# Sequential attention scan: values, turned rows, logits, tanh and first normalisation moved within a block, comparison read from PSUM

### What does this kernel compute?

```python
def step(buf, q_i):                       # 1984 dependent steps, window W = 64, batch 4, D = 256
    ki = concatenate([buf, zeros], axis=1)
    scores = einsum('bwd,d->bw', q_i[:, None, :] * ki, w2_w) + w2_b[0]
    alpha = softmax(scores, axis=1)
    v_i = einsum('bwd,bw->bd', ki, alpha)
    return concatenate([buf[:, 1:, :], v_i[:, None, :]], axis=1), v_i
_, vs = scan(step, feature[:, :W, :], feature @ wq_w + wq_b)
v_local = concatenate([feature[:, :W, :], vs])
y = layer_norm(tanh(v_local) * feature + feature, g, b)
x1 = layernorm(feature + y)
# then routing logits x1 @ wg, a top-2 mixture of 8 experts (H = 1024), and a last layernorm
```

### What does the change do?

- `values(n)` (both halves) leaves the second and third sweep of the next block and stands at the end of its own block, after `flag_sum` and `first_const`; it is done again in each pass of the `While`.
- `turn_rows(n - 3)` moves from behind `first_const` to just behind `turn_coefs`.
- `logits` moves from the fourth sweep to the second; `tanh` on ScalarE from the fifth to the second, `logits_out` to the third.
- The first normalisation `norm_y` moves from ScalarE to VectorE (subtract, multiply), and its `nmean` on GpSimd goes. The statistics of `y` move to the first sweep and `ln_y(n - 1)` to the fifth. The affine part and the residual on GpSimd come one block earlier, at its end.
- The comparison forms the difference from PSUM (`ps_nb1 * rz - X`) and no longer waits for the write of `R`.
- `ps_flag` and `ps_old1n` change places between two banks.

```diff
-        ps_flag = ps_misc[0:1, 448:449]
+        ps_flag = ps_z[0:1, W + E:W + E + 1]
-        ps_old1n = ps_z[:, 0:S]
+        ps_old1n = ps_misc[:, 416:416 + S]
...
             def old1_scores(nb, q, c):
                 pe.wait_ge(apart_ready, nb)
-                if row(nb, 4):
-                    pe.wait_ge(lg_kept, nb - 2)
...
                     if k == 1:
                         if prep:
                             prep_window(n, 1 - p)
-                        hold(pe, "pe", th_done, n - 1)
-                        values(n - 1, 1 - p, 0)
-                    if k == 2:
-                        if prep:
-                            prep_shift(n)
-                        values(n - 1, 1 - p, 1)
-                    if k == 3:
-                        if prep:
-                            prep_old0(n, 1 - p, 1 - p)
                         if row(n, 4):
                             logits(n - 4)
+                    if k == 2 and prep:
+                        prep_shift(n)
+                    if k == 3 and prep:
+                        prep_old0(n, 1 - p, 1 - p)
...
+            def next_start(n, p, prep, c):
                 if prep:
                     old1_scores(n, 1 - p, c + 1)
                 else:
...
                 flag_sum(c)
                 if prep:
                     first_const()
+                hold(pe, "pe", th_done, n)
+                values(n, p, 0)
+                values(n, p, 1)
...
                 turn_coefs(p, pe.snap(extra) + (n - 2) * FIXED + FIXED + 1)
                 if row(n, 3):
-                    if prep:
-                        pe.wait_ge(r1_ready, c + 1)
                     turn_rows(n - 3)
+                next_start(n, p, prep, c)
                 pe.reg_mov(left, PAIRS)
                 load_flag(c)
                 with pe.While(lambda: pe.snap(more) >= 1):
...
+            def norm_y(m):                       # VectorE
+                v.wait_ge(ln_rs[0], m + 1)
+                if not isinstance(m, int) or m > 0:
+                    v.wait_ge(z_done, m)
+                v.tensor_scalar(tn[:], y[:], mv[:, 0, 0:1], rstd[:, 0:1], ALU.subtract, ALU.mult).then_inc(tn_done, 1)
...
-            def compare(t_last, c, p):
-                v.wait_ge(x_done, t_last)
-                v.tensor_tensor(dif[:], X[0][:, 0:W], R[p][:, 0:W], ALU.subtract).then_inc(dif_ready, 1)
+            def compare(c, p):
+                v.scalar_tensor_tensor(dif[:], ps_nb1[:, 0:W], rz, X[0][:, 0:W], ALU.mult, ALU.subtract
+                                       ).then_inc(dif_ready, 1)
...
                     if k == 0:
                         v.tensor_copy(Asb[:, AB:ALEN], ps_nb0[:, 0:GX + 1]).then_inc(b_kept, 1)
                         if row(n, 2):
-                            ln_y(n - 2)
+                            ln_stats(n - 2, 0, y)
...
                     if k == 3 and row(n, 2):
-                        ln_stats(n - 2, 0, y)
-                    if k == 4 and prep:
-                        prep_old0(n, 1 - p)
+                        norm_y(n - 2)
+                    if k == 4:
+                        if prep:
+                            prep_old0(n, 1 - p)
+                        ln_y(n - 1)
```

More of the change, by code:

```diff
@@ L170, in build @@
         rstd = sb("rstd", [P, 2])
-        nmean = sb("nmean", [P, 2])
+        nmean = sb("nmean", [P, 1])
         LG = sb("LG", [P, NT, E])
@@ L220, in build @@
         ct_psum, ct_ready, c_saved = sem("ct_psum"), sem("ct_ready"), sem("c_saved")
-        ln_st, ln_ag, ln_ve, ln_rs, ln_nm = ([sem(f"{s}{i}") for i in range(2)]
-                                             for s in ("ln_st", "ln_ag", "ln_ve", "ln_rs", "ln_nm"))
+        ln_st, ln_ag, ln_ve, ln_rs = ([sem(f"{s}{i}") for i in range(2)] for s in ("ln_st", "ln_ag", "ln_ve", "ln_rs"))
+        ln_nm = sem("ln_nm")
         v_done, th_done, y_done, tn_done, tg_done, tb_done, z_done = (
@@ L373, in inv_std @@
                 pool.tensor_tensor(rstd[:, i:i + 1], vare[:, i:i + 1], const("neg_half"), ALU.pow).then_inc(ln_rs[i], 1)
-                hold(pool, "pool", ln_rs[i], m + 1)
-                pool.tensor_scalar(nmean[:, i:i + 1], mv[:, i, 0:1], rstd[:, i:i + 1], -1.0, ALU.mult, ALU.mult
-                                   ).then_inc(ln_nm[i], 1)
+                if i == 1:
+                    hold(pool, "pool", ln_rs[1], m + 1)
+                    pool.tensor_scalar(nmean[:], mv[:, 1, 0:1], rstd[:, 1:2], -1.0, ALU.mult, ALU.mult
+                                       ).then_inc(ln_nm, 1)
             def ln_affine(m):
@@ L405, in scan_block @@
             def scan_block(n, p):
-                if row(n, 3):
-                    ln_affine(n - 3)
-                    ln_residual(n - 3, row(n, 4))
+                if row(n, 2):
+                    inv_std(0, n - 2)
                 if scanned(n + 1):
@@ L412, in scan_block @@
                     inv_std(1, n - 3)
+                if scanned(n + 2):
+                    fetch_s0(n + 2, p)
                 if row(n, 2):
[L414 to L417, removed]
+                    ln_affine(n - 2)
                 if row(n, 3):
                     keep_x1(n - 3)
+                if row(n, 2):
+                    ln_residual(n - 2, row(n, 3))
             pool.wait_ge(ld_init, 16 * 5)
@@ L723, in sweeps @@
                         prep_const(n, 1 - p)
-            def scan_block(n, p):
-                prep = scanned(n + 1)
-                sweeps(n, p, prep)
-                c = checks(pe, n, extra)
-                turn_coefs(p, pe.snap(extra) + (n - 2) * FIXED + FIXED + 1)
+            def next_start(n, p, prep, c):
                 if prep:
@@ L737, in scan_block @@
                     first_const()
+                hold(pe, "pe", th_done, n)
+                values(n, p, 0)
+                values(n, p, 1)
+            def scan_block(n, p):
+                prep = scanned(n + 1)
+                sweeps(n, p, prep)
+                c = checks(pe, n, extra)
+                turn_coefs(p, pe.snap(extra) + (n - 2) * FIXED + FIXED + 1)
                 if row(n, 3):
-                    if prep:
-                        pe.wait_ge(r1_ready, c + 1)
                     turn_rows(n - 3)
+                next_start(n, p, prep, c)
                 pe.reg_mov(left, PAIRS)
@@ L794, in _ @@
             first_const()
+            pe.wait_ge(th_done, 1)
+            values(1, 1, 0)
+            values(1, 1, 1)
             for n in range(2, 4):
@@ L803, in _ @@
             for n in range(NT, NT + 4):
[L804 to L807, removed]
                 if row(n, 4):
@@ L914, in _, with tanh @@
                         ACT.Identity, bias=bias0[:, b:b + 1]).then_inc(s0_ready, 1)
-            def tanh(m):
-                act.wait_ge(v_done, m * 2 + 2)
+            def tanh(m, c):
+                act.wait_ge(v_done, c * 2 + 2)
                 if not isinstance(m, int) or m > 0:
@@ L921, in tanh @@
                 act.activation(th[:], ps_v, ACT.Tanh).then_inc(th_done, 1)
[L923 to L927, removed]
             def norm_x1(m):
-                act.wait_ge(ln_nm[1], m + 1)
+                act.wait_ge(ln_nm, m + 1)
                 if not isinstance(m, int) or m > 0:
@@ L933, in norm_x1 @@
                     act.wait_ge(x1T_psum, m)
-                act.activation(x1s[:], z[:], ACT.Identity, bias=nmean[:, 1:2], scale=rstd[:, 1:2]).then_inc(x1_done, 1)
+                act.activation(x1s[:], z[:], ACT.Identity, bias=nmean[:], scale=rstd[:, 1:2]).then_inc(x1_done, 1)
             def rows_out(m):
@@ L984, in scan_block @@
                             rows_out(n - 4)
-                    if k == 2 and prep:
-                        prep_zero(n, 1 - p)
+                    if k == 1:
+                        tanh(n - 1, checks(act, n, extra))
+                    if k == 2:
+                        if prep:
+                            prep_zero(n, 1 - p)
+                        if row(n, 4):
+                            logits_out(n - 4)
                     if k == 3 and prep:
                         prep_old0(n)
[L989 to L996, removed]
+                    if k == 4 and row(n, 3):
+                        norm_x1(n - 3)
                 if prep:
@@ L1014, in _ @@
             act.sem_inc(lg_kept, 1)
-            tanh(0)
+            tanh(0, 0)
             prep_zero(1, 0)
@@ L1030, in _ @@
                 if row(n, 1):
-                    tanh(n - 1)
+                    tanh(n - 1, checks(act, n, extra))
+                if row(n, 4):
+                    logits_out(n - 4)
                 if row(n, 3):
                     norm_x1(n - 3)
[L1034 to L1037, removed]
             act.wait_ge(route, ROUTE_GAP)
@@ L1208, in scan_block @@
                     if k == 3 and row(n, 2):
-                        ln_stats(n - 2, 0, y)
-                    if k == 4 and prep:
-                        prep_old0(n, 1 - p)
+                        norm_y(n - 2)
+                    if k == 4:
```

(10 more changed lines are left out.)

### What does the profiler show before the change?

One profiled execution on the slowest core, in us unless ns is written; L12 is line 12 of the kernel. 1 busy time (PEld: TensorE's weight loads), 2 busy tenths in 40 slices (PEclk: granted clock), 3 DMA queues, 4 the chain that ended last, 5 costly groups with the idle time before them and its releaser, 6 DMA issues.

```text
span 2358.1 us, 39958 instructions
## 1 busy us (share of the span) xinstructions
PE 1911.9 (81%) x11923; PEld 1593.8 (68%) x11923; DVE 1051.9 (45%) x3152; ACT 663.1 (28%) x1567; POOL 743.3 (32%) x1234
## 2 busy tenths in 40 slices
PE   5688889989989989989994879999999999994000
PEld 5577777777777777777772558788887888883000
DVE  2233333333333333333334955545455545454665
ACT  2422222222222222222221024343434444341000
POOL 1122233333333333333332052222222213203776
PEclk9866767667667666676675889999999999997555
DMA  5400000000000000000000011221212212104444
GB/s 127 134 2 10 0 9 9 9 9 0 9 9 9 9 9 0 9 9 9 9 9 10 0 45 43 82 74 46 81 46 81 72 54 74 52 27 129 132 132 125
DMA packets 81657, 100.40 MB, mean 43 GB/s; under 512 B 16985, under 2 KB 71074, under 8 KB 81442
## 3 DMA queue, kind: packets, MB, share of 16 engines
q1 hardware_dynamic: 69282, 65.75, 8.9%
q0 software_dynamic: 12288, 33.57, 5.0%
HBM read 65.74 MB, written 33.56 MB: 42 GB/s over the span
## 4 chain that ended last, share of the span: by engine, by line
PE 71%; issue 10%; DVE 8%; POOL 8%; ACT 2%; DMA 1%; ACTq 0%; POOLq 0%; SPq 0%; DVEq 0%
PE bank L506 69%; POOL wbuf L484 4%; DVE h_low L1380 1%; DVE dif L1148 1%; ACT h_high L1060 1%; PE bank L575 1%; DVE Ct L1152 1%; DVE w_low L1368 1%; POOL Dn L403 1%; PE bank L849 1%; DVE R L1143 1%; ACT arena L911 1%; POOL shift_b L401 1%; POOL col L399 1%; DVE col L1150 0%
## 5 line engine op out<-in xcount | busy, mean ns | idle before, releaser
L506 PE MATMUL bank<-w_both,h_high 128*128 128x512 f32 x1024 | 367.0, 402 | 26.0 <-DVE h_low L1380 13.8
L1065 ACT ACTIVATE arena<-bank,b1T 128x512 f32<-128x512 f32 x256 | 176.5, 689 | 541.6 <-PE bank L506 541.0
L1380 DVE TENSOR_TENSOR h_low<-arena,h_high 128x512 fp32r<-128x512 f32 x256 | 196.3, 778 | 234.1 <-ACT h_high L1060 234.1
L459 POOL DMA_INDIRECT stage<-x_rows,slot_token x128 | 137.9, 1077 | 510.3 <-PE bank L849 359.7
L506 PE MATMUL bank<-w_both,h_low 128*128 128x256 f32 x1024 | 286.2, 280 | 0.0
L967 ACT ACTIVATE Ein<-bank,col 128x128 f32<-128x128 f32 x322 | 118.2, 367 | 544.9 <-DVE col L1139 524.7
L506 PE MATMUL bank<-X,Ein 128*128 128x132 f32 (+1 forms) x1140 | 256.1, 356 | 1.5 <-DVE X L1143 1.3
L1139 DVE RECIPROCAL col<-bank 128x1 f32<-128x1 f32 x384 | 64.5, 168 | 425.0 <-PE bank L506 420.8
L506 PEld LDWEIGHTS bank<-w_both,h_high 128*128 128x128 f32 x1024 | 193.6, 189 | 76.4 <-DVE h_low L1380 18.6
L506 PEld LDWEIGHTS bank<-X,Ein 128*128 128x128 f32 x1140 | 213.0, 256 | 37.6 <-issue 34.7
L506 PE MATMUL bank<-R,Eold 128*128 128x132 f32 x744 | 202.7, 405 | 33.1 <-issue 32.2
(11 more groups left out here) (174 smaller groups left out, 3100.7 us busy)
## 6 DMA issues: line engine op xcount, KB each, us to landing
wbuf<-in_L_ffn_w SPq DMA_DIRECT2D x16, 1024.0 KB, 8.2
expert_out<-orow SPq DMA_DIRECT2D x32, 512.0 KB, 2.9
stage<-in_L_attn_feature SPq DMA_DIRECT2D x64, 128.0 KB, 2.5
x_rows<-xs SPq DMA_DIRECT2D x16, 512.0 KB
out<-stage SPq DMA_DIRECT2D x64, 128.0 KB, 2.6
xs<-x_rows SPq DMA_DIRECT2D x8, 512.0 KB, 8.2
stage<-x_rows,slot_token POOLq DMA_INDIRECT x128, 2.9
wbuf<-expert_out,slot_get POOLq DMA_INDIRECT x128, 2.9
```

Of the source, the lines that this page charges most:

```text
L459: pool.indirect_dma_start(stage[j % 2][:, t, :], None, x1d, bass.IndirectOffsetOnAxis(ap=slot_token[:, n:n + 1], axis=0), bounds_check=NT ...
L506: return pe.matmul(o, l, r, start=start, stop=stop, **kw)
L1065: act.activation(h_raw[:, m, :], ps_h[m % len(ps_h)][:], ACT.Relu, bias=b1T[:, bass.ds(e, 1), m:m + 1].rearrange("p o m -> p (o m)")).then ...
L1380: v.tensor_tensor(h_low[:, m, :], h_raw[:, m, :], h_high[:, m, :].bitcast(F32), ALU.subtract).then_inc(h_ready, 1)
```

### How fast was the old version?

| what | value |
|---|---|
| median of 3 runs | 2357.19 us (2356.31 to 2358.26) |
| profiled execution, its own time | 2359.86 us |
| its span | 2358.1 us |
| mean granted TensorE clock | 0.781 |
| TensorE matmul busy | 1911.9 us (81%) |
| VectorE, ScalarE, GpSimd busy | 1051.9, 663.1, 743.3 us (45%, 28%, 32%) |
| chain that ended last | PE 71%, issue 10%, DVE 8%, POOL 8% |

### Faster or slower?

The edit saved 7.2% of the run time.

The changed kernel takes 2190.26 us (median of 4 runs, 2175.96 to 2266.93; a fifth took 2219.66) against 2356.75 us for the kernel before in the same runs, or 167 us less: a ratio of 0.9278, with a 95% interval of 0.9229 to 0.9327. That is outside the forecast range of 2270 to 2356 us, on the fast side, and over four times the forecast gain of 37 us. The profiled execution was the longest of the runs, 2266.93 us with a span of 2265.0 us at a mean granted clock of 0.830 where the others had 0.859 to 0.884, so the ratio leaves it out and its rows show the effect smaller than the median does.

What follows compares the result with a forecast made beforehand. TensorE was taken to bound the scan. A saving of 0.65 us a block, 40 us, less 5 us for the extra passes, gave 35 us and a forecast of 2320 us, between 2270 and 2356.

Steps and rivals of the forecast that it cites:

- The clock: the step that failed: At the end of a block the clock goes from 1.00 to 0.50; a shorter hole may let more blocks stay high.
- The saving at an equal clock: At the end of each block, hidden transposes, issue time and a shorter comparison were to save 0.65 us, 40 us in all.
- hidden transposes: Transposes of rows, 0.63 us at the low clock, moved into TensorE's 0.74 us wait for the coefficients: 0.45 us hidden.
- The 5 us for values done again in extra passes: The 6 extra passes do both halves of the values once more, costing about 5 us in all.
- Moving the values is close to neutral: Values leave the sweeps and return in full behind the constants, where TensorE waits for nothing; with the logits, close to neutral.
- The difference takes half when it is read from PSUM: The 0.70 us difference delaying the coefficients' copy was expected to take half that from PSUM, saving 0.1 us on average.
- 0.1 us of the issue time hides under the values: Of 0.47 us of issue ahead of the next first sweep, 0.1 us should pass under the queued values.
- VectorE has more to do in the first and fifth sweep, which may cost a few microseconds: In the first and fifth sweep VectorE gets more work, which may cost a few microseconds.
- The way to a slower kernel: Thinner middle sweeps and longer VectorE work keep the clock low longer; one more microsecond a block gives 2385 us; chance 0.12.

### Why the direction was right and the size far off

**The main cause.** The kernel is 7.2% faster (2190.26 against 2356.75 us) because TensorE keeps its 2.4 GHz clock across the turn from one block to the next in many blocks, where before it fell to 1.2 GHz. Two moves bring this about together: the transposes of the finished rows, put into the wait for the turned coefficients, and the values, put behind the constants ahead of the next first sweep. With these two moves alone the kernel took 2162 us (ratio 0.916); with the first alone 2401 us (1.028), slower than before; with the rest of the change but not the first move 2328 us (0.997), and with the rest but not the second 2301 us (0.988). Two transposes that compute nothing, added to the old kernel in the same wait, gave 2155 us (0.927), and the same two transposes in the middle of the block 2399 us (1.021). That pair shows that the clock is the mechanism, and not the order of useful work: with the useless transposes in the wait TensorE was busy for 1663 us in place of 1912, though it had 124 matmuls more. The kernel before had no block at full clock from end to end, the kernel after had 30 of 61 in its profile; such a block takes 13.3 or 13.8 us, one at the low clock 20.5 or 20.9.

**The clock: the step that failed.** The prediction had the fall of the clock, from 1.00 just before the idle time to 0.50 just after it, and said that a shorter hole may keep it up. It then left the clock out of the sum and let it only widen the range, by 50 us. By the next paragraph an equal clock accounts for about 14 us of the gain; what remains, about 150 of 167 us, is put down to the clock. A bound stood in the rows: all matmuls of a low-clock block cost 20.2 us of TensorE's time against about 13.4 to 14.2 in the blocks where the clock was mostly up, so a block can differ by 6 to 7 us, and twenty blocks changed in this way are worth 120 us or more. The Trainium skill, in "TensorE: Matmul & The Clock Gate", section "HAM oscillation — how this bites in real kernels", describes a loop in which a wait in each iteration puts the clock down again, so that every iteration starts slow. The waits of that loop, for DMA, are given there as about 3 to 5 us. Here the clock fell with much shorter ones: in the kernel before TensorE waits 0.74 us for VectorE and up to 1.18 us for issue, and no idle stretch near a fall was longer.

**The saving at an equal clock: also wrong, and smaller than forecast.** The prediction summed 0.65 us a block: 0.45 from hidden transposes, 0.1 from a shorter comparison and 0.1 from hidden issue time. A block at the low clock went from 21.15 to 20.92 us, 0.23 us, when compared with one of its own kind (every second block has about 0.4 us more idle time). At the full clock, where the kernel before has no blocks, those of the old kernel with the two useless transposes stand for it, since these lie wholly in the wait: 13.53 and 14.03 us against 13.33 and 13.79 us, 0.20 and 0.24 us. Over 61 blocks that makes about 14 us. The term that was most in error is the hidden transposes. They did fill the wait, but in their old place they had already covered issue time ahead of the next first sweep. When they alone were moved, TensorE's idle time there grew, at the low clock, from 0.47 to 0.84 us, and the block went from 21.15 to 21.09 us: 0.06 us and not 0.45. The 5 us for values done again in extra passes did not show: what of the scan lies outside the 61 blocks took 51.6 us before and 51.3 us after.

**"Moving the values is close to neutral": right for a block to within 0.4 us, wrong for the kernel.** With the values back in the sweeps a block takes 0.2 to 0.4 us less at the full clock and 0.2 us more at the low one. But that kernel took 2301 us, 111 us more, with 16 blocks at full clock. Its stretch ahead of the next first sweep holds less work, yet a useless copy of the values in that place made it 2416 us, so that the empty stretch is the reason is not shown. Moving the transposes out of that stretch, without the values to take their place, cost the old kernel 55 us.

**"The difference takes half when it is read from PSUM": the duration about right, the reason not.** It went from 0.70 to 0.28 us. Yet with the old comparison, on SBUF, the kernel with only the two moves shows 233 ns for it on average, against 526 in the kernel before. And with the old comparison put back alone in the changed kernel, blocks took as long as with the new one at either level, so its term of 0.1 us was nothing. What made it long before was GpSimd: by the timeline the difference ran from 826.78 us for 0.70 us, and a product of two SBUF operands on GpSimd from 826.67 us for 0.73 us. Groups of VectorE's instructions, first the kernel before, then after, then with the two moves alone:

```profile
L1148 DVE TENSOR_TENSOR dif<-X,R 128x64 f32<-128x64 f32 x68 | 35.8, 526 | 2.3
L1123 DVE SCALAR_TENSOR_TENSOR y<-th,xs 128x256 f32<-128x256 f32 x64 | 27.3, 427 | 3.5 <-ACT tn L927 2.7 <-DVE flag L1163 0.8
```

```profile
L1106 DVE SCALAR_TENSOR_TENSOR y<-th,xs 128x256 f32<-128x256 f32 x64 | 41.9, 655 | 13.0 <-ACT th L913 12.9
L1136 DVE SCALAR_TENSOR_TENSOR dif<-bank,col,X 128x64 f32<-128x64 f32 x68 | 18.7, 275 | 0.0
```

```profile
L1147 DVE TENSOR_TENSOR dif<-X,R 128x64 f32<-128x64 f32 x68 | 15.8, 233 | 2.3
```

The change moved the affine part on GpSimd beside another operation of VectorE that reads two operands from SBUF: `y` went from 427 to 655 ns. The Trainium skill, in "SBUF — State Buffer", section "SBUF: two separate sides", has VectorE with two SBUF inputs and a GpSimd operation that reads SBUF take turns on a shared pair of ports; these rows agree, as does the comparison with one operand in PSUM, which stays at 275 ns.

**"0.1 us of the issue time hides under the values": wrong.** At the low clock 0.66 us of idle time stand ahead of the first sweep in the kind of block where it was 0.47 us before. The values do cover some of it: with them back in the sweeps it is 0.85 us.

**"VectorE has more to do in the first and fifth sweep, which may cost a few microseconds": it makes a wait, at another place, and costs nothing in the end.** At full clock TensorE waits 0.39 us ahead of the fifth sweep, since the fourth reciprocal came behind the statistics of `z` (0.43 and 0.18 us), and the logits, which had covered this, no longer stand in the fourth sweep. But a full-clock block with the old logits and normalisation and only the two moves takes 13.32 or 13.87 us against 13.33 or 13.79: it has no such wait, but waits 1.00 us instead of 0.56 for GpSimd's `Dn`. The timeline of the kernel after:

```profile
891.27 0.43 DVE L1111 BATCH_NORM_STATS2 stat<-z 128x6 f32<-128x256 f32 x1
891.85 0.18 DVE L1113 BATCH_NORM_AGGREGATE mv<-stat 128x2 f32<-128x6 f32 x1 [0.15 <-DVE stat L1111]
892.06 0.17 DVE L1128 RECIPROCAL col<-bank 128x1 f32<-128x1 f32 x1
892.26 0.37 ACT L953 ACTIVATE Ein<-bank,col 128x128 f32<-128x128 f32 x1 [0.50 <-DVE col L1128]
...
892.71 0.49 PE L507 MATMUL bank<-X,Ein 128*128 128x132 f32 x2 [0.39 <-ACT Ein L953]
```

**The way to a slower kernel** was named rightly, work taken out of one stretch keeping the clock low for longer, but placed in the middle sweeps. The kernel that was slower had work taken out of the end of the block: 2401 us with the transposes moved alone.

**What stays open.** The kernel with the values in the sweeps and a useless copy of them at the end has the same turn as the changed kernel and took 2416 us; small matmuls in the wait gave little over half of what whole-array transposes of the same duration gave (2253 against 2155 us). So it was not settled what in the turn keeps the clock up; shown is only which moves do. Why every second block has 0.4 us more idle time is open too. The logits, the normalisation on VectorE and the new comparison cost a full-clock block nothing, but the ratio is 0.916 without them, 0.928 with them, and 0.959 with the comparison alone undone; by what way they change the number of blocks at full clock is open.

### What carries over to other kernels?

Where TensorE's granted clock swings between its two levels, list the blocks with their clock first: a block that is 0.2 us shorter at an equal clock is a small gain, one that no longer loses the clock a large one, and the sum must hold a term for it. Compare only blocks of one kind: two kinds that took turns, 0.4 us apart, could hide the small gain or treble it. Test the term of the clock with work that computes nothing, once in the suspected wait and once elsewhere; two such kernels tell the clock from the order of work. And before work is moved into a wait, see what wait it leaves behind: transposes taken out of 0.84 us of issue time to fill another hole saved 0.06 us a block and made the kernel slower.

### What did the runs show of the hardware?

- Two useless 128x128 transposes a block, 0.38 us at full clock, made a 2339 us kernel 7.3% faster in a wait and a 2352 us kernel 2.1% slower elsewhere.
- The result depends on the pattern into which blocks and clock settle: 2399 us with two useless transposes in mid-block and 2416 us with the useless copy of the values, each with one pair of blocks (16.71 and 20.78 us, 16.53 and 21.01 us) that repeats over hundreds of microseconds, and 2401 us with nothing added and only the transposes moved.
- TensorE's clock fell with no idle stretch longer than 1.18 us near the fall: 35 times from 270 us to the end of the scan in the kernel before, each within 3.1 us behind a turning.
- The two blocks in the loop's body differ by about 0.4 us of idle time ahead of the next first sweep, at either clock level (13.33 and 13.79 us, 20.53 and 20.92 us).
- The same comparison of 64 columns took 233 or 526 ns on average and up to 0.70 us, by what GpSimd did beside it.
